# A decoder layer on one core: feed-forward products of the masked half placed between those of the second attention, all its exponentials in one stretch, weights split in place

## What was changed

- The feed-forward items of the masked half are begun as soon as this half's second norm is there: scores, transposes and the router's products stand between the products of items 0 to 6. The first attention treats the masked half first.
- Behind item 6 stands one stretch (`window`) with the second scores, values and denominators. ScalarE does all exponentials of the second attention in it, with one load of its table.
- One instruction now does maxima, or exponentials, of two chunks (four neighbouring banks of PSUM).
- The raw weights are loaded at the program's start into the place where their low parts will stand, and split in place. `mult` is no longer multiplied into the second weights on GpSimd (17 instructions) but is a scale in the two instructions that split an item's result.
- The product of an item is written back into its bank of PSUM, instead of SBUF. The reciprocal roots of the attended rows, and those of the third norm's first half, are done by GpSimd with a power.
- The other half takes its gated units first and the two shared ones last.

```diff
+ORDERS = [list(range(U)), list(range(SHARED, U)) + list(range(SHARED))]
+ITEMS = [(s, u) for s in range(B) for u in ORDERS[s]]
+K = 6
+GBANK = [5 if n <= K else (5, 3)[(n - K - 1) % 2] for n in range(NI)]
+HBANK = [(0, 1, 7)[n % 3] if n <= K else (1, 4, 0)[(n - K - 1) % 3] for n in range(NI)]
...
+        with nc.sbuf_tensor("w1raw", [P, U, 2 * P], F32) as w1raw, nc.sbuf_tensor("w2raw", [P, U, D], F32) as w2raw:
+            pass
+        w1lo = sb("w1lo", [P, U, 2 * P], F32R)
+        w2lo = sb("w2lo", [P, U, D], F32R)
...
         def _(pe):
+            after = hooks(
+                (0, lambda: router(0)), (1, lambda: qstack(0)), (1, lambda: qstack(1)), (1, lambda: qstack(2)), (1, lambda: qstack(3)),
+                (2, lambda: scores(0)), (2, lambda: comb_transposes(0)), (3, lambda: scores(2)), (4, lambda: scores(4)), (6, lambda: gated_bias(0)),
+                (7, lambda: scores(6)), (9, lambda: scores(8)), (12, lambda: max_transposes(0, 0)), (14, lambda: max_transposes(0, 1)), (12, lambda: scores(10)),
+                (13, lambda: scores(12)), (15, lambda: scores(14)), (18, lambda: max_transposes(1, 0)), (19, lambda: max_transposes(1, 1)),
+                (3 * K + 2, lambda: window()),
+                (3 * K + 3, lambda: den_bc(1)), (3 * K + 5, lambda: wo_x(0)), (3 * K + 5, lambda: wo_x(1)),
+                (3 * K + 12, lambda: x2_transposes(1)), (3 * K + 15, lambda: router(1)), (3 * K + 21, lambda: comb_transposes(1)),
+                (3 * U + 8, lambda: gated_bias(1)), (3 * U + 14, lambda: y_transposes(0)))
+
+            def window():
+                scores_T(0)
+                scores_T(2)
+                scores_T(4)
+                pv(0, 0)
+                pv(0, 1)
...
+                scores_T(14)
+                den_bc(0)
+                pv(1, 2)
+                pv(1, 3)
+
+            for n in range(NI + LAG):
                 if n == U:
                     residual(1)
+                for part in range(2):
+                    if n < NI:
+                        fc1(n, part)
+                        run(after, 3 * n + part)
                 if n >= LAG:
                     fc2(n - LAG)
+                run(after, 3 * n + 2)
...
         def _(act):
+            def window():
                 act.preload_act_table_set("natural_log_exp_and_others")
+                for n in range(0, 16, 2):
+                    probabilities(n)
+                den_inverse(0)
+                den_inverse(1)
+                act.preload_act_table_set("gelu_and_others")
...
         def _(dve):
-                dve.scalar_tensor_tensor(out=a[:, n % 2, :], in0=bank[2 + n % 2][:], scalar=b1_sb[:, u, 0:1],
+                dve.scalar_tensor_tensor(out=bank[HBANK[n]], in0=bank[HBANK[n]], scalar=b1_sb[:, u, 0:1],
                                          in1=gl[:, n % 2, :], op0=add_, op1=mul_).then_inc(S["a_ready"], 1)
...
-                dve.tensor_tensor(alo[:, n % R, :], a[:, n % 2, :], ahi[:, n % R, :].bitcast(F32), sub_)\
+                dve.scalar_tensor_tensor(out=alo[:, n % R, :], in0=bank[HBANK[n]], scalar=mult_sb[:, u:u + 1],
+                                         in1=ahi[:, n % R, :].bitcast(F32), op0=mul_, op1=sub_).then_inc(S["alo_ready"], 1)
```

More of the change, by code:

```diff
@@ L59, in sem, with ps @@
             return ctx.enter_context(nc.semaphore(name))
-        bank = [ctx.enter_context(nc.psum_tensor(f"bank{i}", [P, 512], F32)) for i in range(8)]
+        def ps(name, n):
+            t = ctx.enter_context(nc.psum_tensor(name, [P, n, 512], F32))
+            return t, [t[:, i, :] for i in range(n)]
+        _, low = ps("low", 3)
+        quad, mid = ps("quad", 4)
+        _, high = ps("high", 1)
+        bank = low + mid + high
+        with nc.sbuf_tensor("w1raw", [P, U, 2 * P], F32) as w1raw, nc.sbuf_tensor("w2raw", [P, U, D], F32) as w2raw:
+            pass
+        w1lo = sb("w1lo", [P, U, 2 * P], F32R)
+        w2lo = sb("w2lo", [P, U, D], F32R)
+        w1hi = sb("w1hi", [P, U, 2 * P], F32R)
+        w2hi = sb("w2hi", [P, U, D], F32R)
         ident = sb("ident", [P, P])
@@ L199, in build @@
+                 "w1hi_ready w1lo_ready w2hi_ready w2lo_ready g_mm h_mm gelu_done gc_ready a_ready ahi_ready alo_ready fc2_mm "
+                 "yT0_ready yT1_ready yt_mm st3_done mv3_ready lnv3_done rstd3_ready res_ready stored").split()
         S = {n: sem(n) for n in names}
-        slot_filled = [[sem(f"slot_filled{s}{j}") for j in range(UPL)] for s in range(B)]
+        slot_filled = [sem(f"slot_filled{j}") for j in range(UPL)]
         block = ctx.enter_context(nc.Block())
-        PAIRS = [(2, 3), (6, 7), (0, 1), (4, 5)]
+        PAIRS = [(0, 1), (4, 5), (2, 3), (6, 7)]
@@ L219, in build, with slot @@
[L219 to L232, removed]
+        OUTBANK = [2, 7]
+        XBANK = [6, 7]
+        YTBANK = [2, 6]
+        CHUNKS = [0, 2, 4, 6, 1, 3, 5, 7]
+        CHUNKS_T = [0, 2, 1, 3, 4, 6, 5, 7]
+        def slot(k):
+            return k // G, k % G
         def hooks(*steps):
@@ L239, in hooks, with run, last_user @@
             return after
[L241 to L254, removed]
+        def run(after, n):
+            for step in after.get(n, ()):
+                step()
+        def last_user(banks, n):
+            return max((m for m in range(n) if banks[m] == banks[n]), default=None)
         @block.sync
@@ L327, in _ @@
             for b in range(B):
-                mm(bank[4 + b][:], wA_sb[:, 0:D], xT_sb[:, b * N:(b + 1) * N], start=True, stop=True).then_inc(S["q_mm"], 1)
+                mm(bank[4 + b], wA_sb[:, 0:D], xT_sb[:, b * N:(b + 1) * N], start=True, stop=True).then_inc(S["q_mm"], 1)
             for b in range(B):
@@ L366, in num, with kstack @@
                 r.then_inc(S["num_mm"], 1)
+            def kstack(g):
+                pe.wait_ge(S["ld_wks"], 16)
+                if g == 2:
+                    pe.wait_ge(S["kst_full"], 1)
+                if g == 3:
+                    pe.wait_ge(S["o_ready"], 3)
+                mm(bank[KSTBANK[g]][:, 0:B * NS], wks_sb[:, g, :], ctx_sb[:], start=True, stop=True).then_inc(S["kst_mm"], 1)
             def o_transposes(i):
@@ L389, in wo_a, with means, mean_rows @@
                 r.then_inc(S["wo_mm"], 1)
+            def means():
+                pe.wait_ge(S["vx_ready"], 2)
+                for b in range(B):
+                    mm(bank[6][:, b:b + 1], vx[:, b, 0, :], mcol[:], start=True, stop=False)
+                    i = mm(bank[6][:, b:b + 1], vx[0:C2, b, 1, :], mcol[0:C2, :], start=False, stop=True)
+                i.then_inc(S["mean_mm"], 1)
+            def mean_rows():
+                pe.wait_ge(S["mvbc_ready"], B)
+                pe.wait_ge(S["mvt_ready"], B)
+                pe.wait_ge(S["ld_wo"], 16)
+                for b in range(B):
+                    i = mm(bank[6][:, 128 + b * P:128 + (b + 1) * P], mv_bc[:, b, :], wo_sb[:], start=True, stop=True)
+                i.then_inc(S["cb_mm"], 1)
@@ L391, in _ @@
             num(0)
+            num(2)
+            values()
             num(1)
+            num(3)
+            kstack(0)
             o_transposes(0)
-            pe.wait_ge(S["vx_ready"], 2)
-            kstack(3)
-            pe.wait_ge(S["kst_full"], 1)
-            for b in range(B):
-                mm(bank[7][:, b:b + 1], vx[:, b, 0, :], mcol[:], start=True, stop=False)
-                i = mm(bank[7][:, b:b + 1], vx[0:C2, b, 1, :], mcol[0:C2, :], start=False, stop=True)
-            i.then_inc(S["mean_mm"], 1)
@@ L420, in _ @@
-            pe.wait_ge(S["x1T_ready"], B)
-            pe.wait_ge(S["ld_wqs"], 16)
-            pe.wait_ge(S["o_ready"], 4)
-            pe.wait_ge(S["oT_ready"], 2)
-            for g in range(G):
-                mm(bank[g][:, 0:B * NS], wqs_sb[:, g, :], x1T[:].rearrange("p b n -> p (b n)"), start=True, stop=True)\
+            o_transposes(1)
+            kstack(1)
+            means()
+            wo_a(0)
+            kstack(2)
+            mean_rows()
+            o_transposes(2)
+            o_transposes(3)
@@ new lines, in _, with x1_transposes, qstack @@
+            kstack(3)
+            wo_a(1)
+            def x1_transposes():
+                pe.wait_ge(S["kst_full"], 4)
+                pe.wait_ge(S["oT_ready"], 2)
+                for b in range(B):
+                    pe.wait_ge(S["x1_ready"], 6 + 2 * b)
+                    for j in range(2):
+                        r = nc.tensor.transpose(bank[3][:, (2 * b + j) * P:(2 * b + j + 1) * P], x1[:, b * TPB + 2 + j, :], ident[:])
+                r.then_inc(S["x1T_mm"], 1)
+            def qstack(g):
+                if g == 0:
+                    pe.wait_ge(S["x1T_ready"], B)
+                    pe.wait_ge(S["ld_wqs"], 16)
+                    pe.wait_ge(S["x1_ready"], 4)
+                if g == 3:
+                    pe.wait_ge(S["qs_ready"], 1)
+                mm(bank[QSTBANK[g]][:, 0:B * NS], wqs_sb[:, g, :], x1T[:].rearrange("p b n -> p (b n)"), start=True, stop=True)\
@@ L440, in scores @@
```

(164 more changed lines are left out.)

855 lines of the change are left out of this document (361 added, 494 removed).

## What the kernel has to compute

```
x = layernorm(x + linear_attention(x))          # x: 2 x 512 x 128, 16 heads of 8
x = layernorm(x + cross_attention(x, ctx))      # ctx: 2 x 154 x 128, softmax, mask b = (i >= j - 154 + 512)
x = layernorm(x + moe(x))

def moe(x):                                     # 1024 rows
    comb = top3(softmax(x @ gate_w.T)), normalised         # 1024 x 15
    h = x @ fc1_w[e].T + b ;  xh, g = halves of h          # 15 experts, and 2 shared units
    a = gelu(g) * xh * mult[e]
    y = sum_e comb[:, e] * (a @ fc2_w[e].T + b2[e])  +  shared units without a gate
```

## The kernel as it stood

| | us |
|---|---|
| time, median of 3 runs (lowest, highest) | 177.43 (175.4, 177.85) |
| span of the profiled execution (the one that the page shows) | 175.9 |
| TensorE busy | 153.6 (87%) |
| VectorE busy | 118.5 (67%) |
| ScalarE busy | 90.0 (51%) |
| GpSimd busy | 84.3 (48%) |
| one product of an item on VectorE, mean (L1029) | 0.750 |
| one low part of an item on VectorE, mean (L1034) | 1.147 |
| one product with the gates on GpSimd, mean (L779) | 1.338 |

### Its profile

How to read it: one execution, slowest core, us unless ns; L and a number is a source line. 1 busy time by engine, 2 the same in 40 slices (tenths; PEclk the granted TensorE clock), 3 DMA queues, 4 the chain that set the end, 5 groups by cost and what they waited for, 6 DMA issues and landing times.

```text
span 175.9 us, 2648 instructions
## 1 busy us (share of the span) xinstructions
PE 153.6 (87%) x867; PEld 107.7 (61%) x867; DVE 118.5 (67%) x285; ACT 90.0 (51%) x183; POOL 84.3 (48%) x128
## 2 busy tenths in 40 slices
PE   7998956877938999999998889999999999999750
PEld 2776943534525568685875666777687877777330
DVE  0385599995696210705457996999764799998973
ACT  2355735951320245246398765666456556665731
POOL 8508719949999400000025507555504765555400
PEclk9999999855555555569999999999999999999997
DMA  5689255000000000003302422431070233431022
GB/s 151 171 230 348 74 237 156 0 0 0 4 0 0 0 4 0 0 11 128 113 15 61 156 70 60 132 112 54 28 221 26 95 141 118 123 124 34 2 60 60
DMA packets 9433, 14.59 MB, mean 83 GB/s; under 512 B 1566, under 2 KB 4398, under 8 KB 9164
## 3 DMA queue, kind: packets, MB, share of 16 engines
q1 hardware_dynamic: 9132, 13.90, 25.3%
q10 hardware_dynamic: 288, 0.52, 1.0%
HBM read 13.84 MB, written 0.59 MB: 82 GB/s over the span
## 4 chain that ended last, share of the span: by engine, by line
PE 63%; DVE 16%; issue 11%; POOL 5%; DMA 2%; ACT 2%; DVEq 0%; POOLq 0%
PE bank L621 6%; PE bank L623 6%; PE bank L622 6%; PE bank L632 5%; POOL ek L779 5%; PE bank L634 3%; PE bank L633 3%; PE bank L516 3%; PE bank L490 3%; DVE xb L845 2%; PE bank L322 2%; PE bank L315 2%; PE bank L503 2%; PE bank L474 2%; DMA pT<-comb_d 2%
## 5 line engine op out<-in xcount | busy, mean ns | idle before, releaser
L779 POOL TENSOR_TENSOR ek<-ek,pT 128x512 f32<-128x512 f32 x30 | 40.1, 1338 | 66.1 <-ACT ek L1066 66.1
L1034 DVE TENSOR_TENSOR alo<-late,stacks 128x512 fp32r<-128x512 f32 x34 | 39.0, 1147 | 0.8 <-ACT stacks L1066 0.7
L1029 DVE SCALAR_TENSOR_TENSOR late<-bank,b_sb,ek 128x512 f32<-128x512 f32 x34 | 25.5, 750 | 12.3 <-POOL ek L779 5.8
L1066 ACT ACTIVATE ek<-bank,b_sb 128x512 f32<-128x512 f32 x34 | 23.3, 685 | 13.5 <-PE bank L623 13.5
L1066 ACT ACTIVATE stacks<-late 128x512 fp32r<-128x512 f32 x34 | 21.4, 630 | 15.1 <-DVE late L1029 15.0
L621 PE MATMUL bank<-x2hi,w1hi 128*128 128x512 f32 x68 | 27.7, 407 | 1.4 <-DVE late L1029 1.4
L623 PE MATMUL bank<-x2hi,w1lo 128*128 128x512 f32 x68 | 26.8, 395 | 0.0
L622 PE MATMUL bank<-x2lo,w1hi 128*128 128x512 f32 x68 | 26.7, 393 | 0.0
L1066 ACT ACTIVATE pT<-bank 128x308 f32<-128x308 f32 (+1 forms) x32 | 7.4, 302 | 20.6 <-PE bank L503 20.6
L632 PE MATMUL bank<-stacks,w2hi 128*128 128x512 f32 x34 | 15.1, 444 | 2.6 <-DVE alo L1034 2.5
L621 PEld LDWEIGHTS bank<-x2hi,w1hi 128*128 128x128 f32 x68 | 12.8, 188 | 6.8 <-DVE late L1029 2.7
(11 more groups left out here) (182 smaller groups left out, 276.7 us busy)
## 6 DMA issues: line engine op xcount, KB each, us to landing
pT<-comb_d SPq DMA_DIRECT2D x30, 256.0 KB, 3.3
early<-w1T_d SPq DMA_DIRECT2D x1, 1536.0 KB, 6.2
late<-w2T_d SPq DMA_DIRECT2D x1, 1088.0 KB, 4.9
early<-w1T_d SPq DMA_DIRECT2D x1, 640.0 KB, 5.4
early<-xT_d ACTq DMA_DIRECT2D x2, 256.0 KB, 4.5
x_sb<-x_d SPq DMA_DIRECT2D x1, 512.0 KB, 8.6
out_d<-y SPq DMA_DIRECT2D x4, 128.0 KB, 1.8
wA_sb<-wA_d SPq DMA_DIRECT2D x1, 256.0 KB, 4.0
```

The lines of the kernel that those rows point to most:

```text
L779: pool.tensor_tensor(gl[:, n % 2, :], gl[:, n % 2, :], comb_bc[:, s, e % UPL, :], ALU.mult).then_inc(S["gc_ready"], 1)
L1029: dve.scalar_tensor_tensor(out=a[:, n % 2, :], in0=bank[2 + n % 2][:], scalar=b1_sb[:, u, 0:1], in1=gl[:, n % 2, :], op0=add_, op1=mul_).t ...
L1034: dve.tensor_tensor(alo[:, n % R, :], a[:, n % 2, :], ahi[:, n % R, :].bitcast(F32), sub_)\
L1066: return nc.scalar.activation(out, in_, f, **kw)
```

## Forecast, written ahead of the run

TensorE was taken to bound: item 0 at 35 us, 75 us of items, about 42 of other work, 7 of tail make 159; 4 of waits and 4 of low clock give 167 us, between 157 and 181.

## Timing with the edit

The edit cost 2.8% of the run time.

The changed kernel took 185.34 us in the median (180.82 to 187.93, 4 runs) against 177.34 us before; the ratio is 1.0278, 95% interval [1.0146, 1.041]. Built again without an edit and run beside the experiments it took 181.11 us (181.01 to 181.57) against 177.8, a ratio of 1.0206 [1.015, 1.0262]. It is slower by 2 to 3% (1.5 to 4.1% by the intervals), where 167 us were forecast. Single executions of both kernels differ with the clock that TensorE is granted, and the ratios compare the fast ones alone, which is why 1.0278 is less than 185.34 divided by 177.34. The profile shown here is that of the second build, whose execution spans 179.4 us (before: 175.9).

What follows compares the result with a forecast made beforehand.

Steps and rivals of the forecast that it cites:

- the clock term of the sum: In the window of small products of the second attention: half of them at the low clock adds about 4 us.
- the sum of 167: Whole kernel: start at 35 us, items 75, other TensorE work 42, tail 7, waits 4, low clock 4 us.
- 35 forecast: Masked half, after its second norm, transposes and a split: item 0 can start at about 35 us.
- the 4 that were forecast: TensorE's waits for item 2's gates and for VectorE, as busy as TensorE before the window: 4 us.
- 7 forecast: Kernel's end: norm and stores behind the last output product take 7 us.
- a microsecond at most: GpSimd's dropped multiplications and the shorter ending, off the path or small: worth a microsecond at most.
- The named way to a slower kernel: From 35 us to the window's end the clock stays low: item 7 beyond 100 us, about 190 us; slower had 0.20.

## Afterwards

### Why the forecast of 167 us was wrong

- **The main cause of the outcome is TensorE's low clock in three places where TensorE bounds.** With its waits covered by matmuls that change no result the changed kernel took 174.9 us, and with eight more of 0.22 us in the stretch of the exponentials 170.0 us (168.3 at best, mean clock 0.99), against 181.1 us without an edit and 177.8 us of the kernel before beside all of them. The same order, with 1.7 us of useless work more on its path, is 5% faster than the kernel before where the clock is mostly held.
- **The step that failed** is the clock term of the sum. The forecast gave the low clock one place, the stretch, and 4 us for it ("half of them at the low clock adds about 4 us"); everywhere else it took the high clock for granted, without a reason. The runs show about 14.5 us in three places. In the stretch it is 8 us: it lasted 21.6 us at 0.53, while with 32 matmuls added and the clock at 1.00 it lasted 20.9 us, of which these are 7, so that about 14 are its own. Ahead of the stretch it is 3 us: with the waits there filled, the stretch began at 69.65 instead of 72.47 us. Behind it, it is 4 us: with TensorE's wait for the attended rows at item 10 filled and the clock high, the rest took 81.3 instead of 85.3 us. The times agree: the lowest of either kernel are 181.01 and 168.26 us, 12.75 us apart, and 1.7 us of added work on the path come on top. With this in place of 4 us the sum of 167 becomes 177 to 178. Of the 3.5 us that are left, 1.7 lie outside the span (181.13 against 179.4 us), which a sum of places in the span leaves out; the rest was not taken apart, but that wait at item 10, 3.21 us long, stood in no term.
- **That the order would make the clock fall was not seen.** The new order treats the masked half first and has nothing for TensorE between 22.9 and 28.1 us: 5.21 us idle, where the kernel before had transposes and query stacks, and shorter waits up to 33 us. Item 0, the router and the query stacks then ran at 0.52 from 34 to 43 us. Filling the 5.21 us alone left the clock low there (0.51); filling the shorter waits as well held it at 1.00. At item 10 TensorE waits 3.21 us for the attended rows, and from 111 to 121 us it runs at 0.50; with that wait filled the clock was 1.00 from 106 to 118 us. The Trainium skill (the page "TensorE: Matmul & The Clock Gate", section "What's actually happening") says that "the default state is throttled, and activity releases the throttle". The trace agrees for these two places in so far as the clock was low behind the waits, high again behind 9 and 10 us of full work, and high throughout where the waits were filled.
- **The third place is not idle time.** In the stretch of the exponentials only scores of 32 rows, masks, values and denominators are left; TensorE is busy in 20.71 of 21.7 us and has 0.53. One matmul of 128 x 512 behind each pair of scores held the clock in some executions only: the mean over the span was 0.99 in two of five, 0.972 in two, and 0.924 in one, with 0.51 in the stretch. Why the clock falls here stays open. The sentence of the Trainium skill quoted above ("TensorE: Matmul & The Clock Gate", "What's actually happening") does not fit this place if activity is read as busy time, since TensorE hardly paused by the records; the measurement decides. The kernel before showed this already between 60 and 78 us (18.40 of 18.5 us busy at 0.52); the forecast read the row and then gave the stretch half of the high clock.
- **Why slower than before, and not merely less fast, is in part argued.** The old kernel had the low clock for 43 us, too, but in 24 of them TensorE was idle for 5.9 us, mostly behind VectorE, so that the low clock cost it less than its length says; how much less no run shows. The change fills such waits with feed-forward products, which is what it could do for the time, and makes TensorE the bound there, so that its microseconds at the low clock count in full.
- **What was right.** Item 0 begins at 34.2 us (35 forecast). TensorE bounds the items behind the stretch (73.55 of 77.9 us busy). Between 50 and 72 us scores, maxima and items run side by side at the high clock, TensorE busy in 19.5 of 22 us; from 43 to 72 us it waits 3.9 us, about the 4 that were forecast. The ending from the last output product takes 6.9 us (7 forecast). VectorE's and GpSimd's smaller work, 17 and 7 us, was not tested alone; GpSimd's was forecast to be worth a microsecond at most. With the clock held the time is 168.3 to 170.0 us, 1.7 us of it added work: the overlap that the change aims at came as forecast, and the clock term was mis-sized.
- **The named way to a slower kernel** was that the mix of scores, waits and items would not hold the clock from 35 us to the end of the stretch, so that item 7 begins beyond 100 us and the kernel takes about 190 us. In the second build it came in part: item 0, half of item 1 and the stretch ran at the low clock, but the mix held 1.00 from 50 to 72 us, and item 7 began at 94.1 us. In the profiled execution of the first build it came almost as named: 0.50 from 47 to 62 us with TensorE busy throughout, item 7 at 100.9 us, 187.93 us in all. The wait at item 10 was in neither account.
- **What stays open.** With its clock raised to 0.86 and 0.91 by 96 small matmuls and 7 larger ones the kernel before took 177.1 us, no less than without them; but the small ones alone are about 11 us of TensorE's time at the high clock, an estimate from 0.66 us for six of them, and fewer were not tried, so that the old order may have as much to gain. The runs show that the new order with added matmuls beats the old without, and not which is the faster at the same clock.

### What to carry to other kernels

A reordering that gathers the small products in one stretch, or leaves TensorE without work while another engine normalises, has to be costed at the clock that it leaves behind, and the row of the clock is to be read against what bounds in that place: low beside a full TensorE is paid for, here 21.6 us in place of about 14 in the stretch, while low beside waits can cost less than its length. A few matmuls without use in places where TensorE waits anyway, and one here and there among small products, can be worth the trouble, here 11 of 181 us; but count them, since three per pair of scores and one per values product took 7 us on the path, while one per pair took 1.7 us and held the clock in some executions only.

### What the runs showed of the hardware that was not expected

- Nine microseconds of uninterrupted work (34 to 43 us, 9.00 of 9 busy, with the router's products of 16 columns in the middle) ran at 0.52; the clock rose only at their end. In the first build's profiled execution 15.00 us of 15 busy (47 to 62 us) ran at 0.50.
- The same program spans 166.5 or 175.7 us with eight added matmuls, 9 us apart, with a mean clock of 0.99 or 0.924; the trace of the longer one has 0.51 in the stretch.
- The low part of an item on VectorE, with both inputs in SBUF, took 1.147 us in the mean before; with one input in PSUM, as an instruction that also scales, it takes 0.741. In the kernel before, the last two took 0.68 and 0.69 us, when GpSimd's products were over; whether this is the cause was not tested.
